# Local attention over a window of five: order, operands and engines of its stage rebuilt

## The chip, the core and the metric

The kernel runs on one core of a Trainium2 chip. The metric is the device time of one execution in microseconds (us). The engines are TensorE (PE, its weight loads PEld), VectorE (DVE), ScalarE (ACT), GpSimd (POOL) and SyncE (SP); each works through its own list in order, and they meet by semaphores.

## The reference

A decoder layer over 64 sequences of 64 tokens with 128 features: local attention over five neighbours, a gated linear-attention block (mLSTM) with a context, and two layers of causal attention with a gated feed-forward part. The change touches the first block only, which computes, on x normalised by mean and variance:

```python
q = proj(Wq, bq); k = proj(Wk, bk); v = proj(Wv, bv)      # 16 heads of 8 features
scores = einsum('bhqd,bhkd->bhqk', q, k) / sqrt(8)
band = (j >= i - 2) & (j <= i + 2)
attn = softmax(where(band, scores, -1e9), axis=-1)
out = einsum('bhqk,bhkd->bhqd', attn, v)
x = x + einsum('bsd,ed->bse', out, Wo) + bo
```

## The kernel before

The program has four phases: `window` (this block), `mlstm`, `causal` and `ffn`. In `run`, steps 0 to 9 of `window` come first, then `mlstm(0)`, then `window` 10 and 11, then `mlstm(1)` and what follows. Every engine walks the same list of steps, so the order in which an engine's work stands is the order in which the code of its `step` function is written.

`window` takes the 4096 tokens as 8 groups of 512 (4 tiles of 128). A step holds work of several groups at once: step i does the normalisation of group i, the projections of i-1, scores of i-2, probabilities of i-3 and the output of i-4. Within a group, tokens lie on the partitions for normalisation, softmax and residual, and features lie on the partitions for q, k, v and the five window products. The stations are, by line of before:

- VectorE takes statistics (L129, L132), ScalarE makes the reciprocal deviation; VectorE makes a_shift (L404); ScalarE writes a_h (L348).
- TensorE transposes h (L245), ScalarE copies hT (L315), TensorE projects q, k, v (L219), ScalarE copies them with bias (L331, L341, L359).
- The window products q * k at places 0 to 4 (L365): VectorE does places 0, 1, 2, GpSimd places 3, 4.
- TensorE folds the five products over the 8 features of a head into scores, 16 heads times 5 places on 80 partitions of one PSUM bank (L232), ScalarE copies scT (L322), TensorE transposes to tokens (L277).
- VectorE adds the mask (L419), takes the maximum (L422), subtracts (L425); ScalarE takes exp (L354); one step later VectorE sums (L384), inverts (L389), normalises (L394).
- TensorE transposes the probabilities (L285); ScalarE and VectorE split them into two rounded parts p_hi (L337) and p_lo (L430).
- For each place TensorE spreads the probabilities over the features (L225, L226; two PSUM banks in turn), VectorE multiplies by v (L372), GpSimd adds the five results in four sums in a row (L466) to a_attnT.
- TensorE multiplies by Wo (L266) and VectorE adds to X (L410); the bias bo has been added to X by GpSimd (L473).

A matmul of fp32 data shows as two records in the trace. The line L645 and L633 that the prediction also names are matmuls of `mlstm`, on parts of the array (64 rows by 64 columns, 32 by 64); L607 is another.

Of the kernel before, what the change touches and what calls it, by code (L numbers as in the profile page):

```python
# [150 lines left out]
def window(t, dram, sb, ps, sem):  # L151
# [4 lines left out]
    winfold = sb("winfold", [P, WIN, WIN * AH])  # L156
# [8 lines left out]
    prob = sb("a_prob", [P, GT, WIN, AH])  # L165
# [6 lines left out]
    acc = sb("a_acc", [P, WIN - 2, GN])  # L172
    attnT = sb("a_attnT", [P, GN])

# [7 lines left out]
    s_sc, s_masked, s_max, s_sub = sem("a_scores_done"), sem("a_masked"), sem("a_max_done"), sem("a_shifted")  # L182
# [4 lines left out]
    s_out, s_res, s_bias = sem("a_out_done"), sem("a_residual_done"), sem("a_bias_added")  # L187
# [6 lines left out]
    s_pads, s_cast = sem("a_pads_zeroed"), sem("a_winspread_ready")  # L194
    maskb = c("winmask").unsqueeze(1).broadcast_to([P, GT, WIN * AH])
    N = GROUPS
    LAG = 4
# [16 lines left out]
    def tensor(pe):  # L214
        def project(g, names):

            for n, w in names:
                wait(pe, (s_q, s_k, s_v)[n], g)
                pe.matmul(ps_qkv[:, n, :], t[w], hT[:, :], start=True, stop=True).then_inc(s_qkv, 1)  # L219

        def spread(g, places):

            for w in places:
                wait(pe, s_pv, WIN * g + max(w - 1, 0))
                pe.matmul(ps_spread[:, w % 2, :], winspread_r[:, w, :], p_hi[:, :], start=True, stop=False)  # L225
                pe.matmul(ps_spread[:, w % 2, :], winspread_r[:, w, :], p_lo[:, :],  # L226
                          start=False, stop=True).then_inc(s_spread, 1)

        def fold(places):

            for w in places:
                mm = pe.matmul(ps_turn[0:WIN * AH, :], winfold[:, w, :], prod[:, w, :],  # L232
                               start=(w == 0), stop=(w == WIN - 1), skip_group_check=True)
            return mm

        def step(i):
            if i == 0:
                pe.wait_ge(s_const, 16)
                pe.wait_ge(s_w, 16)
            if live(i, 1, N):  # L240
                g = i - 1
                pe.wait_ge(s_h, GT * (g + 1))
                wait(pe, s_scT, g - 1)
                for j in range(GT):
                    mm = pe.transpose(ps_turn[:, j * P:(j + 1) * P], h[:, j, :], c("ident"))  # L245
                mm.then_inc(s_turned, 1)
            if live(i, 4, N):
                spread(i - 4, (3,))
            if live(i, 4, N):
                spread(i - 4, (4,))  # L250
            if live(i, 2, N):
                g = i - 2
                pe.wait_ge(s_prod_d, 3 * (g + 1))
                pe.wait_ge(s_prod_p, 2 * (g + 1))
                pe.wait_ge(s_hT, g + 2 if live(i, 1, N) else N)
                if i == 2:
                    pe.wait_ge(s_fold_in, 16)
                fold((0, 1))
            if live(i, 2, N):
                fold((2, 3, 4)).then_inc(s_folded, 1)  # L260
            if live(i, 4, N):
                g = i - 4
                pe.wait_ge(s_acc, 4 * (g + 1))
                pe.wait_ge(s_plo, g + 1)
                for j in range(GT):
                    mm = pe.matmul(ps_out[:, j, :], attnT[:, j * P:(j + 1) * P], t["wo"],  # L266
                                   start=True, stop=True)
                mm.then_inc(s_out, 1)
            if live(i, 1, N):
                pe.wait_ge(s_hT, i)  # L270
                project(i - 1, ((0, "wq"),))
            if live(i, 2, N):
                g = i - 2
                pe.wait_ge(s_scT, g + 1)
                wait(pe, s_masked, g)
                for j in range(GT):
                    mm = pe.transpose(ps_score[:, j * WIN * AH:(j + 1) * WIN * AH], scT[:, j * P:(j + 1) * P],  # L277
                                      c("ident")[0:WIN * AH, 0:WIN * AH])
                mm.then_inc(s_sc, 1)
            if live(i, 3, N):  # L280
                g = i - 3
                pe.wait_ge(s_pn, g + 1)
                wait(pe, s_res, g)
                for j in range(GT):
                    mm = pe.transpose(ps_pT[:, j * P:(j + 1) * P],  # L285
                                      pnorm[:, j, :, :].rearrange("p w h -> p (w h)"), c("ident"))
                mm.then_inc(s_pturned, 1)
            if live(i, 1, N):
                project(i - 1, ((1, "wk"),))
            if live(i, 1, N):  # L290
                project(i - 1, ((2, "wv"),))
            if live(i, 3, N):
                pe.wait_ge(s_plo, i - 2)
                if i == 3:
                    pe.wait_ge(s_cast, 1)
                spread(i - 3, (0, 1))
            if live(i, 3, N):
                spread(i - 3, (2,))
        return step

    def scalar(act):
        def step(i):
# [8 lines left out]
            if live(i, 1, N):  # L311
                g = i - 1
                act.wait_ge(s_turned, g + 1)
                wait(act, s_qkv, 3 * g)
                act.activation(hT[:], ps_turn[:], ACT.Copy).then_inc(s_hT, 1)  # L315
            if live(i, 0, N):
                norm_rstd(act, nm, eps, i)
# [5 lines left out]
            if live(i, 1, N):  # L323
                g = i - 1
                if i == 1:
                    act.wait_ge(s_small, 16)
                    act.wait_ge(s_pads, 4)
                act.wait_ge(s_qkv, 3 * g + 1)
                wait(act, s_prod_d, 3 * g)
                wait(act, s_prod_p, 2 * g)  # L330
                act.activation(q[:], ps_qkv[:, 0, :].rearrange("p (s t) -> p s t", t=SEQ), ACT.Identity,  # L331
                               bias=t["abias"][:, 0:1]).then_inc(s_q, 1)
            if live(i, 3, N):
                g = i - 3
                act.wait_ge(s_pturned, g + 1)
                wait(act, s_spread, WIN * g)
                act.activation(p_hi[:], ps_pT, ACT.Copy).then_inc(s_phi, 1)  # L337
            if live(i, 1, N):
                g = i - 1
                act.wait_ge(s_qkv, 3 * g + 2)  # L340
                act.activation(kpad[:, :, HALF:HALF + SEQ],  # L341
                               ps_qkv[:, 1, :].rearrange("p (s t) -> p s t", t=SEQ), ACT.Identity,
                               bias=t["abias"][:, 1:2]).then_inc(s_k, 1)
            if live(i, 0, N):
                act.wait_ge(s_shift, i + 1)
                wait(act, s_turned, i)
                for j in range(GT):
                    act.activation(h[:, j, :], X[:, i * GT + j, :], ACT.Identity, bias=shift[:, j:j + 1],  # L348
                                   scale=nm.rstd[:, j:j + 1]).then_inc(s_h, 1)
            if live(i, 2, N):  # L350
                g = i - 2
                act.wait_ge(s_sub, g + 1)
                wait(act, s_pn, g)
                act.activation(prob[:], score[:], ACT.Exp, scale=float(AHD) ** -0.5).then_inc(s_exp, 1)  # L354
            if live(i, 1, N):
                g = i - 1
                act.wait_ge(s_qkv, 3 * g + 3)
                wait(act, s_pv, WIN * (g - 3))
                act.activation(vpad[:, g % 4, :, HALF:HALF + SEQ],  # L359
                               ps_qkv[:, 2, :].rearrange("p (s t) -> p s t", t=SEQ), ACT.Identity,  # L360
                               bias=t["abias"][:, 2:3]).then_inc(s_v, 1)
        return step

    def window_product(eng, w, s):
        eng.tensor_tensor(prod[:, w, :].rearrange("p (s t) -> p s t", t=SEQ), q[:], kpad[:, :, w:w + SEQ],  # L365
                          ALU.mult).then_inc(s, 1)

    def vector(dve):
        def weighted(g, w):

            dve.wait_ge(s_spread, WIN * g + w + 1)
            dve.tensor_tensor(pv[:, w, :].rearrange("p (s t) -> p s t", t=SEQ),  # L372
                              ps_spread[:, w % 2, :].rearrange("p (s t) -> p s t", t=SEQ),
                              vpad[:, g % 4, :, w:w + SEQ], ALU.mult).then_inc(s_pv, 1)

        def step(i):
            if live(i, 4, N):
                weighted(i - 4, 3)
            if live(i, 4, N):
                weighted(i - 4, 4)  # L380
            if live(i, 3, N):
                g = i - 3
                dve.wait_ge(s_exp, g + 1)
                dve.tensor_reduce(ssum[:], prob[:].rearrange("p j w h -> p j h w"), X_AXIS,  # L384
# [58 lines left out]
            if live(i, 3, N):  # L443
                weighted(i - 3, 1)
# [1253 lines left out]
```

## Time and profile before

| | before |
|---|---|
| three runs | 885.95, 889.39, 889.9 us |
| the profiled execution | 889.54 us, span 887.6 us |
| PE busy | 786.0 us (89%) |
| DVE busy | 694.6 us (78%) |
| ACT busy | 494.9 us (56%) |
| POOL busy | 561.9 us (63%) |
| mean granted clock of TensorE | 0.877 |

Busy shares are means over phases with different limits; a view cut by stretches of time tells more. A granted clock of 1.00 is 2.4 GHz, 0.50 is 1.2 GHz. "x10" behind a row is a count of instructions or records.

### The profile page before, as it was taken

To read this page: it belongs to the slowest core of one execution; us is meant where nothing else is said; L and a number is where in the kernel's file an instruction comes from. 1 tells how busy PE (TensorE), PEld (TensorE's weight loads), DVE (VectorE), ACT (ScalarE), POOL (GpSimd) and SP (SyncE) were. 2 spreads that over 40 slices of the span, in tenths; PEclk is the share of its full clock that TensorE was granted. 3 is DMA by queue.
4 is the path that set the end of the run, shared out by engine and by line. 5 is a ranking of instruction groups with operands and counts; after the bars stand their busy time and mean duration, and the time that the engine had idled before them with its cause. 6 is when DMAs were issued, how large, how long until landed. Compare 5 with 4: busy or idle time off the path is not lost.

```text
span 887.6 us, 23658 instructions
## 1 busy us (share of the span) xinstructions
PE 786.0 (89%) x8856; PEld 595.9 (67%) x8864; DVE 694.6 (78%) x1480; ACT 494.9 (56%) x1156; POOL 561.9 (63%) x566
## 2 busy tenths in 40 slices
PE   4788885599896799999999689999999999986996
PEld 1244443387784587878878567867888787865885
DVE  4588853477774899999999759869999999974994
ACT  4334311146563677777777544457777777763441
POOL 4276762233432788889888634548898988972441
PEclk8899885555555799999999979999999999996999
DMA  9200000011120000000000000000000000000011
GB/s 285 46 1 0 1 0 1 0 38 37 39 65 1 1 3 3 3 2 2 3 3 1 2 2 1 1 1 2 3 3 2 3 3 3 2 3 1 25 37 36
DMA packets 27839, 14.70 MB, mean 17 GB/s; under 512 B 17792, under 2 KB 25088, under 8 KB 27728
## 3 DMA queue, kind: packets, MB, share of 16 engines
q1 hardware_dynamic: 27056, 12.32, 5.3%
q8 instruction: 72, 1.18, 0.6%
q10 hardware_dynamic: 672, 0.88, 0.3%
q14 instruction: 39, 0.32, 0.1%
HBM read 11.10 MB, written 2.10 MB: 15 GB/s over the span
## 4 chain that ended last, share of the span: by engine, by line
POOL 35%; PE 28%; issue 20%; DVE 11%; ACT 5%; POOLq 1%; DMA 0%; DVEq 0%; ACTq 0%
POOL c_rot L1243 11%; POOL c_rsum L1253 10%; POOL c_pnorm L1234 7%; PE ps L232 4%; PE ps L1346 4%; PE ps L645 2%; PE ps L1321 2%; PE ps L1323 2%; PE ps L1322 2%; DVE a_prod L365 2%; POOL c_ssc L1228 2%; PE ps L219 2%; POOL a_acc L466 1%; PE ps L266 1%; POOL X L896 1%
## 5 line engine op out<-in xcount | busy, mean ns | idle before, releaser
L1253 POOL TENSOR_TENSOR c_rsum<-c_rcos,c_rsin 128x512 f32<-128x512 f32 x128 | 160.9, 1279 | 19.7 <-DVE c_rsin L1161 19.7
L1243 POOL TENSOR_TENSOR c_rot<-c_rsum,c_inv 128x512 f32<-128x512 f32 x128 | 130.8, 1042 | 7.5 <-ACT c_inv L1115 3.9
L1160 DVE TENSOR_TENSOR c_rcos<-ps,c_costab 128x512 f32<-128x512 f32 x128 | 87.9, 687 | 30.4 <-ACT c_sq L1090 29.9
L981 PE MATMUL ps<-wqkv_hi,c_x_hi 128*128 128x512 f32 x192 | 88.5, 461 | 10.9 <-DVE c_x_lo L1187 10.5
L1234 POOL TENSOR_TENSOR c_pnorm<-c_prob,c_sinv 128x512 f32<-128x512 f32 x64 | 66.7, 1042 | 40.1 <-DVE c_sinv L1200 40.1
L1090 ACT ACTIVATE c_sq<-ps 128x512 f32<-128x512 f32 x128 | 75.3, 589 | 26.0 <-PE ps L983 22.4
L1161 DVE TENSOR_TENSOR c_rsin<-ps,c_sintab 128x512 f32<-128x512 f32 x128 | 87.2, 681 | 0.0
L1096 ACT ACTIVATE c_qkT<-ps 128x512 f32<-128x512 f32 x128 | 76.1, 595 | 3.6 <-PE ps L1067 3.6
L1192 DVE TENSOR_REDUCE c_ss<-c_sq 128x16 f32<-128x1024 f32 x64 | 77.4, 1209 | 0.0
L982 PE MATMUL ps<-wqkv_lo,c_x_hi 128*128 128x512 f32 x192 | 76.9, 400 | 0.0
L983 PE MATMUL ps<-wqkv_hi,c_x_lo 128*128 128x512 f32 x192 | 76.8, 400 | 0.0
L1007 PEld LDWEIGHTS ps<-lwo,c_oT 128*128 128x128 f32 x512 | 68.2, 195 | 8.0 <-ACT c_oT L1145 3.0
L1067 PE MATMUL ps<-const,c_rot 128*128 128x128 f32 x512 | 69.0, 276 | 3.3 <-POOL c_rot L1243 2.7
L1007 PE MATMUL ps<-lwo,c_oT 128*128 128x128 f32 x512 | 69.6, 280 | 1.8 <-ACT c_oT L1145 1.6
L1474 POOL TENSOR_TENSOR f_rstd<-f_vareps,const 128x4 f32<-128x4 f32 x16 | 17.8, 1115 | 74.9 <-DVE f_vareps L1445 74.9
L1067 PEld LDWEIGHTS ps<-const,c_rot 128*128 128x128 f32 x512 | 58.0, 142 | 6.5 <-POOL c_rot L1243 5.5
L1131 ACT ACTIVATE c_pT<-ps 128x512 f32<-128x512 f32 x64 | 38.4, 599 | 36.8 <-PE ps L1052 36.8
L365 POOL TENSOR_TENSOR a_prod<-a_q,kpad 128x512 f32<-128x512 f32 x16 | 32.0, 2016 | 41.9 <-ACT kpad L341 35.3
L1197 DVE TENSOR_REDUCE c_ssum<-c_prob 128x8 f32<-128x512 f32 x64 | 43.3, 677 | 14.7 <-ACT c_prob L1139 14.7
L1052 PE MATMUL ps<-const,c_pnorm 128*128 128x128 f32 x256 | 43.7, 295 | 9.8 <-POOL c_pnorm L1234 9.8
L1378 ACT ACTIVATE f_gelu<-ps,ffncols 128x512 f32<-128x512 f32 (+1 forms) x48 | 33.0, 687 | 32.7 <-PE ps L1323 32.7
L232 PE MATMUL ps<-a_prod,winfold 128*80 128x512 f32 x80 | 46.3, 738 | 5.1 <-DVE a_prod L365 5.1
(181 smaller groups left out, 2012.1 us busy)
## 6 DMA issues: line engine op xcount, KB each, us to landing
b_ctxT<-in_ctxT SPq DMA_DIRECT2D x8, 256.0 KB, 3.0
ctxpad<-in_ctx SPq DMA_DIRECT2D x32, 64.0 KB, 2.6
out<-Y SPq DMA_DIRECT2D x8, 256.0 KB, 2.3
wqkv<-in_wqkv SPq DMA_DIRECT2D x2, 768.0 KB, 7.8
w<-in_w SPq DMA_DIRECT2D x2, 341.0 KB, 5.7
X<-in_x SPq DMA_DIRECT2D x2, 256.0 KB, 5.5
X<-in_x SPq DMA_DIRECT2D x1, 512.0 KB, 8.7
lwo<-in_lwo SPq DMA_DIRECT2D x2, 256.0 KB, 6.1
```

The source lines that it names most:

```text
L232: mm = pe.matmul(ps_turn[0:WIN * AH, :], winfold[:, w, :], prod[:, w, :], start=(w == 0), stop=(w == WIN - 1), skip_group_check=True)
L981: pe.matmul(out, x_hi[:, g % 2, :], w_hi[:, cols], start=True, stop=False)
L982: pe.matmul(out, x_hi[:, g % 2, :], w_lo[:, cols], start=False, stop=False)
L983: pe.matmul(out, x_lo[:, g % 2, :], w_hi[:, cols], start=False, stop=True).then_inc(s_qkv, 1)
L1007: mm = pe.matmul(ps_y, oT[:, x, :], t["lwo"][layer][:, x, :], start=(x == 0), stop=(x == LH // 2 - 1))
L1067: mm = pe.transpose(ps_qkT[n][:, x * P:(x + 1) * P], rot[:, 2 * y:2 * y + 2, :].rearrange("p s k -> p (s k)"), c("ident"))
L1160: dve.tensor_tensor(rcos[:, heads], qk[:, heads], costab[:, heads], ALU.mult).then_inc(s_rcos, 1)
L1161: dve.tensor_tensor(rsin[:, heads].rearrange("p h (u d) -> p h u d", u=2), halves[:, heads, ::-1, :], sintab[:, heads].rearrange("p h (u d ...
L1192: dve.tensor_reduce(ss[:], sq[:], X_AXIS, ALU.add).then_inc(s_ss, 1)
L1234: pool.tensor_tensor(pnorm[:], prob[:, g % 2], sinv[:].unsqueeze(2).broadcast_to([P, LH, SEQ]), ALU.mult).then_inc(s_pn, 1)
L1243: pool.tensor_tensor(rot[:, heads], rsum[:, heads], inv[:, heads].unsqueeze(2).broadcast_to([P, LH, LHD]), ALU.mult).then_inc(s_rot, 1)
L1253: pool.tensor_tensor(rsum[:, heads], rcos[:, heads], rsin[:, heads], ALU.add).then_inc(s_rsum, 1)
```

## The change

All of it lies in `window`, apart from waits of `mlstm` on semaphores with other names, one conversion moved from `mlstm` to `window` (ident16), and a constant.

- **Window products.** VectorE does places 0 and 1, reading q from PSUM and adding its bias in the same instruction; GpSimd does 2, 3 and 4. The q projection waits until VectorE has read the bank.
- **Fold.** The constant `winfold` has 32 columns for each place instead of 80; places 0 and 1 write partitions 0 to 31, 2 and 3 write 32 to 63, 4 writes 64 to 95. So each matmul uses 32 columns of the array.
- **Mask.** TensorE writes the mask into the score bank as a bf16 matmul with the identity, and adds the transposed scores on it.
- **Softmax.** VectorE reads the scores from PSUM; ScalarE writes exp back to the same PSUM bank; sums and normalisation follow in the same step.
- **Spread.** Each place uses the 32 rows of the array on which its probabilities lie (16 rows for place 4), in three turns: places 0 and 2, 1 and 3, 4, with two banks.
- **Sums and output.** GpSimd adds places 0 and 2, then 1 to that, and separately 3 and 4. TensorE multiplies both sums by Wo onto the same bank, on top of the bias, which it writes there first in two rounded parts.
- **Shifts** are four instructions of one element instead of one of four.
- The stations of one group stand in other steps and in another order.

```diff
-    winfold = sb("winfold", [P, WIN, WIN * AH])
+    winfold = sb("winfold", [P, WIN, 2 * AH])
...
+        def fold(g):
+            pe.wait_ge(s_prod_d, 2 * (g + 1))
+            pe.wait_ge(s_prod_p, 3 * (g + 1))
+            pe.wait_ge(s_hT, min(g + 2, N))
...
+            for w in (0, 2, 4, 1, 3):
+                at = w // 2 * 2 * AH
+                mm = pe.matmul(ps_turn[at:at + 2 * AH, :], winfold[:, w, :], prod[:, w, :], start=(w % 2 == 0),
+                               stop=(w % 2 == 1 or w == WIN - 1), skip_group_check=True)
...
+            pe.matmul(scores, t["ident16"][:], mask16[:].unsqueeze(1).broadcast_to([P, GT, WIN * AH]), start=True,
+                      stop=False, skip_group_check=True)
...
+            for part, start in ((p_hi, True), (p_lo, False)):
+                for w in SPREAD[n]:
+                    rows = slice(w // 2 * 2 * AH, min(w // 2 * 2 * AH + 2 * AH, WIN * AH))
+                    mm = pe.matmul(ps_spread[:, w // 2 % 2, :], winspread_r[rows, w, :], part[rows, :], start=start,
+                                   stop=not start, skip_group_check=True)
...
+            for part in (bo_hi, bo_lo):
+                pe.matmul(ps_out, first_row[:], part[:].unsqueeze(1).broadcast_to([P, GT, D]), start=part is bo_hi,
+                          stop=False, skip_group_check=True)
+            pe.wait_ge(s_acc, 3 * (g + 1))
+            for part in (acc[:, 1, :], attnT):
+                for j in range(GT):
+                    mm = pe.matmul(ps_out[:, j, :], part[:, j * P:(j + 1) * P], t["wo"], start=False,
+                                   stop=part is attnT, skip_group_check=True)
...
+                act.activation(scores, score[:].rearrange("p j w h -> p (j w h)"), ACT.Exp,
+                               scale=float(AHD) ** -0.5).then_inc(s_exp, 1)
...
+            dve.scalar_tensor_tensor(out=in_tokens(prod[:, w, :]), in0=in_tokens(ps_qkv[:, 0, :]),
+                                     scalar=t["abias"][:, 0:1], in1=kpad[:, :, w:w + SEQ],
+                                     op0=ALU.add, op1=ALU.mult).then_inc(s_prod_d, 1)
...
+            out, a, b, ready = ((acc[:, 0, :], pv[:, 0, :], pv[:, 2, :], 2), (acc[:, 1, :], acc[:, 0, :], pv[:, 1, :], 3),
+                                (attnT[:, :], pv[:, 3, :], pv[:, 4, :], 5))[n]
...
-                pool.tensor_tensor(group_rows(X, g), group_rows(X, g),
-                                   t["bo"].unsqueeze(1).broadcast_to([P, GT, D]), ALU.add).then_inc(s_bias, 1)
```

TensorE, one steady step, before: from the fold of a group to the next spreads. The names are tiles, "80x512" is the shape written, "x5" a count.

```order
L232 MATMUL ps<-a_prod,winfold 80x512 x5
L266 MATMUL ps<-w,a_attnT 128x128 x4
L219 MATMUL ps<-a_hT,w 128x512
L277 MATMUL ps<-const,a_scT 128x80 x4
L285 MATMUL ps<-const,a_pnorm 80x128 x4
L219 MATMUL ps<-a_hT,w 128x512 x2
```

TensorE, one steady step now, from the output product to the k projection; `a_bo_hi` and `a_bo_lo` are the parts of the bias, `a_acc` and `a_attnT` the two sums.

```order
L284 MATMUL ps<-a_bo_hi,a_first_row 128x512
L284 MATMUL ps<-a_bo_lo,a_first_row 128x512
L289 MATMUL ps<-w,a_acc 128x128 x4
L289 MATMUL ps<-w,a_attnT 128x128 x4
L224 MATMUL ps<-const,a_h 128x128 x4
L274 MATMUL ps<-a_p_hi,winspread_r 128x512 x2
L274 MATMUL ps<-a_p_lo,winspread_r 128x512 x2
L232 MATMUL ps<-a_hT,w 128x512
L242 MATMUL ps<-a_prod,winfold 32x512 x5
L274 MATMUL ps<-a_p_hi,winspread_r 128x512
L274 MATMUL ps<-a_p_lo,winspread_r 128x512
L262 MATMUL ps<-const,a_pnorm 80x128 x4
```

The output product has moved ahead of the transposes and of the fold of the same step, and it has eight matmuls of 128 columns and two of 512 where it had four.

VectorE, one steady step before, from the residual to the weighted values:

```order
L410 TENSOR_TENSOR X<-ps,X 128x512
L419 TENSOR_TENSOR a_score<-ps,const 128x320
L422 TENSOR_REDUCE a_smax<-a_score 128x64
L425 TENSOR_TENSOR a_score<-a_score,a_smax 128x320
L430 TENSOR_TENSOR a_p_lo<-ps,a_p_hi 80x512
L365 TENSOR_TENSOR a_prod<-a_q,kpad 128x512 x2
L372 TENSOR_TENSOR a_pv<-ps,vpad 128x512
L365 TENSOR_TENSOR a_prod<-a_q,kpad 128x512
L372 TENSOR_TENSOR a_pv<-ps,vpad 128x512 x4
```

VectorE, one steady step now, from the low part to the residual:

```order
L428 TENSOR_TENSOR a_p_lo<-ps,a_p_hi 80x512
L395 TENSOR_SCALAR a_shift<-an_meanvar,an_rstd 128x1 x4
L408 TENSOR_REDUCE a_smax<-ps 128x64
L402 SCALAR_TENSOR_TENSOR a_prod<-ps,small,kpad 128x512
L434 TENSOR_TENSOR a_pv<-ps,vpad 128x512
L413 TENSOR_TENSOR a_score<-ps,a_smax 128x320
L434 TENSOR_TENSOR a_pv<-ps,vpad 128x512
L402 SCALAR_TENSOR_TENSOR a_prod<-ps,small,kpad 128x512
L417 TENSOR_REDUCE a_ssum<-ps 128x64
L419 RECIPROCAL a_sinv<-a_ssum 128x64
L434 TENSOR_TENSOR a_pv<-ps,vpad 128x512
L439 TENSOR_TENSOR X<-ps,X 128x512
```

The low part now stands early in the step, products and weighted values alternate with the softmax, and the softmax of a group lies in one step; its normalisation (L424) and the fourth weighted value follow behind the last row.

## Rows read from the trace of the kernel before

**Rows 1.** Stretches: length, PE, PEld, DVE, ACT, POOL busy, clock, DMA share, GB/s.

```profile
18.88:125.40 106.52, 92.09 (x289) 43.47 (x290) 79.61 (x154) 39.33 (x83) 64.29 (x43) 0.88 0.09 18
125.40:137.40 12.00, 8.82 (x32) 4.08 (x31) 7.52 (x12) 1.66 (x3) 5.86 (x11) 0.93 0.00 0
137.40:149.60 12.20, 6.32 (x39) 5.60 (x40) 1.98 (x13) 3.48 (x10) 2.90 (x4) 0.50 0.01 1
149.60:170.52 20.92, 12.11 (x34) 7.58 (x33) 9.01 (x14) 0.59 (x1) 7.60 (x6) 0.50 0.00 0
```

**Rows 2.** The same view of two single steps, output product to output product.

```profile
69.01:83.32 14.31, 12.45 (x47) 6.18 (x47) 12.86 (x26) 6.02 (x13) 10.60 (x8) 1.00 0.00 0
83.32:98.87 15.55, 14.12 (x48) 6.96 (x49) 13.43 (x27) 6.52 (x15) 11.76 (x8) 0.89 0.01 2
```

**Rows 3.** Chain of waits through the first of them: start, us, what.

```profile
69.01 1.16 PE ps L266 x8
...
73.47 3.79 POOL a_prod L365 x2
...
77.70 1.28 POOL a_acc L466
...
81.94 1.34 POOL a_attnT L466
```

**Rows 4.** Groups by line, VectorE: count, busy us, mean ns, idle before.

```profile
L372 DVE TENSOR_TENSOR a_pv<-ps,vpad 128x512 f32<-128x512 f32 x40 | 26.6, 684 | 7.7 <-PE ps L226 7.6
L365 DVE TENSOR_TENSOR a_prod<-a_q,kpad 128x512 f32<-128x512 f32 x24 | 23.9, 1028 | 1.9 <-ACT kpad L341 1.9
L1413 DVE SCALAR_TENSOR_TENSOR f_gated<-ps,ffncols,f_gelu 128x512 f32<-128x512 f32 x32 | 23.8, 744 | 14.1 <-PE ps L1323 10.8 <-ACT f_gelu L1378 3.3
...
L129 DVE BATCH_NORM_STATS2 an_stats<-X 128x6 f32<-128x128 f32 x32 | 6.9, 275 | 7.0 <-DMA X<-in_x 7.0
...
L422 DVE TENSOR_REDUCE a_smax<-a_score 128x64 f32<-128x320 f32 x8 | 5.6, 704 | 0.3
...
L389 DVE RECIPROCAL a_sinv<-a_ssum 128x64 f32<-128x64 f32 x8 | 4.4, 553 | 0.3
...
L425 DVE TENSOR_TENSOR a_score<-a_score,a_smax 128x320 f32<-128x320 f32 x8 | 3.9, 492 | 0.3
...
L132 DVE BATCH_NORM_AGGREGATE an_meanvar<-an_stats 128x2 f32<-128x6 f32 x32 | 3.0, 158 | 0.3
```

**Rows 5.** Single lines: duration in ns min/median/max, first and last start.

```profile
L365 POOL TENSOR_TENSOR a_prod<-a_q,kpad x16: 1272/1730/2581, 14.8 to 122.1; 128x512 f32<-128x512 f32 x16
...
L404 DVE SCALAR_TENSOR_TENSOR a_shift<-an_meanvar,an_rstd x8: 161/576/1865, 6.4 to 98.2; 128x4 f32<-128x4 f32 x8
```

**Rows 6.** Timeline of TensorE at clock 1.00: start, us, instructions merged.

```profile
64.10 4.46 PE L232 MATMUL ps<-a_prod,winfold 128*80 128x512 f32 x10
69.01 1.16 PE L266 MATMUL ps<-w,a_attnT 128*128 128x128 f32 x8 [0.46 <-POOL a_attnT L466]
70.00 1.02 PE L219 MATMUL ps<-a_hT,w 128*128 128x512 f32 x2
...
71.14 0.60 PE L285 MATMUL ps<-const,a_pnorm 128*80 128x128 f32 x4
...
74.09 0.39 PE L226 MATMUL ps<-a_p_lo,winspread_r 80*128 80x512 f32 x1
74.32 0.40 PE L225 MATMUL ps<-a_p_hi,winspread_r 80*128 80x512 f32 x1
```

**Rows 7.** The same view at clock 0.50, in the drain and in the next stage.

```profile
153.90 2.07 PE L266 MATMUL ps<-w,a_attnT 128*128 128x128 f32 x8 [2.69 <-POOL a_attnT L466]
...
193.00 1.29 PE L633 MATMUL ps<-b_qT,b_ctxT 32*64 32x64 f32 x64
...
195.73 3.63 PE L645 MATMUL ps<-ctxpad,b_weight 64*64 64x33 f32 x64
```

**Rows 8.** Chain of waits in the next stage, at clock 0.50.

```profile
175.86 0.33 PE ps L607 x4
```

More of the change, by code:

```diff
@@ L214, in tensor @@
     def tensor(pe):
[L215 to L234, printed above, removed]
+        def turn(g):
+            pe.wait_ge(s_h, GT * (g + 1))
+            wait(pe, s_scT, g - 1)
+            for j in range(GT):
+                mm = pe.transpose(ps_turn[:, j * P:(j + 1) * P], h[:, j, :], c("ident"))
+            mm.then_inc(s_turned, 1)
@@ new lines, in probs_turn, with spread @@
+        def probs_turn(g):
+            pe.wait_ge(s_pn, g + 1)
+            wait(pe, s_res, g - 1)
+            for j in range(GT):
+                mm = pe.transpose(ps_pT[:, j * P:(j + 1) * P],
+                                  pnorm[:, j, :, :].rearrange("p w h -> p (w h)"), c("ident"))
+            mm.then_inc(s_pturned, 1)
+        def spread(g, n):
+            if g == 0 and n == 0:
+                pe.wait_ge(s_cast, 1)
+            pe.wait_ge(s_plo, g + 1)
+            wait(pe, s_pv, (WIN * g, WIN * g + 2, WIN * g + 3)[n])
+            for part, start in ((p_hi, True), (p_lo, False)):
[3 more added lines that the diff above has]
+                                   stop=not start, skip_group_check=True)
+            mm.then_inc(s_spread, 1)
@@ new lines, in output @@
+        def output(g):
+            pe.wait_ge(s_plo, min(g + 2, N))
+            if g == 0:
+                pe.wait_ge(s_made, 5)
+            wait(pe, s_res, g)
+            for part in (bo_hi, bo_lo):
[3 more added lines that the diff above has]
+            for part in (acc[:, 1, :], attnT):
+                for j in range(GT):
+                    mm = pe.matmul(ps_out[:, j, :], part[:, j * P:(j + 1) * P], t["wo"], start=False,
+                                   stop=part is attnT, skip_group_check=True)
+            mm.then_inc(s_out, 1)
@@ L272, in step @@
[L272 to L298, printed above, removed]
+            if live(i, 3, N):
+                spread(i - 3, 0)
+            if live(i, 4, N):
+                output(i - 4)
@@ L352, in step @@
                 act.wait_ge(s_sub, g + 1)
[L353 to L361, printed above, removed]
@@ L368, in vector, with stats, shifts @@
+        return step
     def vector(dve):
+        over = lambda a: a.unsqueeze(2).broadcast_to([P, GT, WIN, AH])
+        in_tokens = lambda a: a.rearrange("p (s t) -> p s t", t=SEQ)
+        def stats(g):
+            for n, (lo, hi) in enumerate(XPARTS):
+                if lo == g:
+                    dve.wait_ge(s_x[n], 16)
+            norm_stats(dve, nm, X, g)
+        def shifts(g):
+            dve.wait_ge(nm.s_rstd, g + 1)
+            wait(dve, s_h, GT * g)
+            for j in range(GT):
+                dve.tensor_scalar(shift[:, j:j + 1], nm.meanvar[:, j, 0:1], nm.rstd[:, j:j + 1], -1.0, ALU.mult,
+                                  ALU.mult).then_inc(s_shift, 1)
@@ L388, in step @@
[L388 to L389 removed]
+                weighted(i - 3, 0)
+            if live(i, 2, N):
+                shifted(i - 2)
             if live(i, 3, N):
[L391 to L395 removed]
@@ L1640, in shape_constants @@
     spread = spread.reshape(WIN * AH, WIN, P)
-    return out, spread, spread.transpose(2, 1, 0)
+    fold = np.zeros((P, WIN, 2 * AH), np.float32)
+    for w in range(WIN):
+        fold[p, w, w % 2 * AH + p // AHD] = 1.0
+    return out, spread, fold
 def kernel(**inputs):
```

299 lines of the change are left out of this document (153 added, 146 removed).

## The prediction

> **What bounds the kernel now.** I read the page first: its slices of busy share and granted clock show where the program changes character. The diff touches only the first stage, local attention, so I cut the span at the first and the last fold (L232) and at the first and second statistics of the next stage [rows 1]. The window stage with its drain takes 170.5 of 887.6 us; the other 717 us run the same code in both kernels. Four stretches matter: 106.52 us from fold to fold, seven steps of 15.2 us each; 12.00 us from the last fold to the next stage's first statistics; 12.20 us in which that stage's first step runs alone; and 20.92 us in which steps 10 and 11 of the window finish the last two groups. The granted clock is 0.88 in the first of these and 0.50 in the last two.
>
> Next, one undisturbed step at clock 1.00, from one output product to the next: 14.31 us, of which VectorE is busy 12.86, TensorE 12.45, GpSimd 10.60 [rows 2]. VectorE is busy 90% of it. The chain of waits of that step [rows 3] runs through GpSimd all the same: output product, q and k projections and their copies, two window products on GpSimd (3.79), then a chain of four dependent sums (1.28 to 1.34 each), and the next output product. So two limits stand close together: GpSimd's serial sums and VectorE's sheer work.
>
> VectorE's rows [rows 4] show why it is so full. The weighted values, one operand in PSUM and one in SBUF, take 684 ns, 40 times, although GpSimd works beside them. The window products, both operands in SBUF, are of the same size and take 1028 on the mean; the little a_shift takes 161 to 1865 ns, and GpSimd's own products spread from 1272 to 2581 [rows 5]. The two engines hold each other up wherever VectorE reads two SBUF operands.
>
> **The change, part by part.**
>
> VectorE, one group in a steady step. It loses one of three window products and the mask addition, and, with the softmax read straight from PSUM, all large instructions with two SBUF operands. What is left, each from the busy column over eight groups [rows 4]: statistics 0.86 and their aggregation 0.38; five weighted products 3.33; the low part and the residual, of the same size, 0.68 each; two reductions 1.40; reciprocal 0.55; subtraction and normalisation 0.49 each, 0.98; two window products of the form of L1413 (PSUM, column, SBUF) at 744 ns, 1.49. The four new shifts of one element have no row: by four aggregations they cost 0.38, by the median of a_shift (576 ns each [rows 5]) 2.3. I take 0.38, the nearest in size, with nothing gained below it. Sum 10.7 us against 12.86 before.
>
> GpSimd: the bias addition goes, one sum of four goes, one product comes. Three products at 1.3 to 1.7 [rows 5] and three sums at 1.28 make 7.7 to 9.0 us: off the path, and the four sums in a row become two that wait for early products and one behind the last.
>
> ScalarE does the same copies in another order, about 6 us of each step [rows 2]. Exp now writes PSUM, which no row shows: I take it like VectorE's subtraction of the same size, 0.5 (lower end 0.4, upper 0.7 by the 512-wide rows), and at either end VectorE has a product to do meanwhile. The new set-up on GpSimd (mask, bias parts, identity) runs while TensorE waits for the first inputs; if it were late it would cost up to 2 us once, and it can gain nothing.
>
> TensorE. At full clock a 512-column fp32 record comes every 0.43 us, an f32r one every 0.23, four transposes take 0.60, and eight output records take 0.99 to the next start [rows 6]. Per step: two sets of transposes 1.2; three projections 2.6; token scores with the added mask 0.6 (like a set of transposes); bias 0.46 and sixteen output records 1.98, twice as many as now; spread and fold by how far tiles in different array positions overlap. One after the other, ten spread records take 2.3 and ten fold records 4.3: sum 13.4. The later stage has a measure of overlap [rows 7]: 64 records of 64 columns on eight 32x64 positions take 1.29 us, 64 records of only 33 columns on two positions take 3.63, both at clock 0.50. With two positions the spread comes in pairs, 1.4. The fold's five matmuls of two records, each second record waiting for its first and the neighbour starting beside it, make six slots instead of ten, 2.6. Sum 10.8.
>
> New waits. The output product stands between the first spread and the next group's transposes, and holds these, and behind them the q projection and the fold, until the last sum. The q projection waits for VectorE's second product, which now reads q in PSUM: it ends 7.0 us into VectorE's step, and hT is ready at 7.1. Followed once round, last sum, output (2.4), transposes (0.6), hT copy (0.6), q projection (0.9), fold (2.6), last spread, transposes and k projection (0.5, 0.6, 1.0) and k copy (0.7) make 9.9, under the work of either engine. Work bounds the step, not this chain. With the 90% that VectorE reaches now, a step is 10.7 / 0.90 = 12.0 us. Late steps will lose something to half-clock stretches, as the step of 15.55 does now [rows 2]; the first three, with fewer groups in flight, give it back.
>
> The path, stretch by stretch [rows 1]:
> - First fold about 0.6 us later, as the q projection of group 1 stands ahead of it (0.86 at full clock, part of it beside a wait). Seven steps of 12.0 instead of 15.2: 84.0 instead of 106.5. Saved 21.9.
> - Last fold to the next stage's statistics: VectorE has 3 us left of its step and then eleven instructions, 8 to 9 us with one wait for the low part of group 6. 11.7 instead of 12.0, saved 0.3.
> - The next stage's first step: same code, saved nothing.
> - The drain. Softmax of group 7 is one step earlier, so step 10 begins with its low part. At clock 0.50, with output records every 0.21 [rows 7]: weighted product and low part 1.4, spread pair 0.9, output of group 6 with bias 4.3, spread pair 1.2, weighted product 0.7, last spread 1.2 (the residual goes beside it), weighted product 0.7, last sum 1.3, sixteen output records 3.7, residual 0.7: 16.1, and 0.4 for hops, 16.5 instead of 20.9. Saved 4.4. The output waits for all three sums, so no half of it moves ahead.
>
> Sum 26.6 us. The profiled execution took 889.5 us (887.6 span and 1.9 around); the median of the runs is 889.4. 889.5 - 26.6 = 862.9, so I predict **863 us**. Its own range: steps of 11.2 (5% lost) give 858, a drain as TensorE's rows allow another 3; the upper price of the shifts gives steps of 14.1 and 878. 853 to 873 holds most of it.
>
> **Rivals.**
>
> Changes of tile shape cost time. Four 32x64 records of 16 columns between full-width work take 0.33 us in the chain [rows 8], while [rows 7] gives 20 ns per record, less than 0.1 in all: up to 0.27 is the change. A steady step has seven changes (spread, output, spread, projection, fold, spread, transposes). At 0.13 each at full clock TensorE has 11.7 us instead of 10.8 and the step is 11.7 / 0.90 = 13.0: 7 us more, **870**. Against it: the row is at half clock and may hold a load of weights. The Trainium skill, TensorEngine Tiling (Array Packing), section Tiling Modes, says that changing the tiling mode, not just the tile, drains the engine. By that rule this rival holds and the time is 870; the trace agrees only in so far as that one row is longer than its records.
>
> The tiles do not overlap, since these 512-column records are not those of [rows 7]. TensorE then has 13.4 us and bounds the step: 13.4 to 14.7, the latter with the 91% that it reaches in the step of 15.55 [rows 2]. 7 x 14.0 = 98 saves 7.9, the next stretch 0.3, and the drain loses 2 of its 4.4: **879**.
>
> The other side: the clock stays low. After the window TensorE is at 0.50 although it is packed with small tiled records [rows 1, 7], and the change puts narrow tiles in the place of the full-width fold, the longest dense piece of a step. The 10.8 us of full-clock work then bound the step at 10.8 / c. Break-even with the savings of the tail is a step of 15.8 us, c = 0.68; below that the kernel is slower, and at 0.50 throughout a step is 21.6 and the time **930**. Against it: from fold to fold the clock averages 0.88 now [rows 1], and projections and output still stream full width.
>
> That the sums only give way to another wait is possible too. The low part, 2 us into VectorE's step, has 0.7 us of slack behind fold, transposes and ScalarE's copy; a slip there of 2 us in each step costs 14 us, **877**, still not the old time.
>
> **How the numbers follow.** Forecast 0.55, tile changes 0.14, no overlap 0.13, low part late 0.05, low clock 0.13 (0.09 slower, 0.04 near the old time). A difference of 0.5% is 4.4 us, about what the three runs differ by (885.95 to 889.9). Faster 0.87, same 0.04, slower 0.09. The range goes from 852, just below the forecast's own end, to 880, over the middle of the no-overlap case; outside lie the low clock, part of the no-overlap case and a little below.
>
> **What would show it.** Steps from output to output near 12 us with VectorE busy over 85% of them; no window product of VectorE above 0.8 us and GpSimd's near 1.3 to 1.5; a fold that takes under 3 us at full clock (4.3 says no overlap); the next stage's first statistics near 115 us and their second set near 144; a granted clock above 0.8 in the steps. Gaps ahead of spreads and fold in which nothing is waited for would speak for the tile changes. I am wrong if the steps are above 13 us with VectorE and TensorE both under 80%: then a wait that I took to be covered bounds them.

## Result and profile after

The changed kernel takes 848.9 us (median of four runs, 847.8 to 849.1) beside 887.7 for the kernel before on the same chip: ratio 0.956, 95% interval 0.953 to 0.959. The profiled execution took 848.75 us, its span is 846.6; TensorE is busy 91% of it, VectorE 79%, ScalarE 59%, GpSimd 64%, the mean granted clock is 0.892. I had forecast 863 with a range of 852 to 880: the direction was right, the time lies below the range.

The stretches of [rows 1], cut at the same events, in the trace of after (length; PE, PEld, DVE, ACT, POOL busy; clock; DMA share; GB/s):

```profile
19.02:92.18 73.16, 70.65 (x371) 36.85 (x370) 57.05 (x149) 40.35 (x84) 45.03 (x37) 0.98 0.12 24
92.18:102.79 10.61, 9.12 (x59) 5.63 (x57) 9.07 (x17) 1.63 (x3) 5.90 (x11) 1.00 0.00 0
102.79:115.20 12.41, 6.12 (x40) 5.14 (x38) 2.19 (x14) 3.97 (x11) 1.65 (x3) 0.55 0.00 1
115.20:130.62 15.42, 11.20 (x46) 8.74 (x46) 5.34 (x9) 0.00 (x0) 5.09 (x4) 0.61 0.00 0
```

From first to last fold 73.2 us instead of 106.5, 1.4 less up to the next stage's statistics, 0.2 more in its first step, 5.5 less in the drain. With the first fold 0.1 later that is 39.9 of the 40.8 us between the two profiled executions. The other 0.9 falls behind 130.62 and I have no cause for it.

The first of these stretches by steps, fold to fold:

```profile
19.02:26.78 7.76, 6.57 (x30) 2.71 (x30) 4.27 (x12) 5.51 (x12) 3.56 (x3) 1.00 0.99 196
26.78:36.73 9.95, 8.73 (x42) 3.71 (x41) 7.42 (x23) 6.02 (x13) 4.87 (x5) 0.95 0.10 17
36.73:49.07 12.34, 12.31 (x63) 6.37 (x62) 9.36 (x26) 6.15 (x13) 7.56 (x7) 0.90 0.00 1
49.07:60.24 11.17, 11.14 (x62) 6.18 (x61) 9.75 (x27) 6.15 (x13) 7.37 (x7) 1.00 0.01 1
60.24:71.42 11.18, 11.15 (x63) 6.19 (x62) 9.76 (x27) 6.16 (x13) 7.37 (x7) 1.00 0.01 1
71.42:82.59 11.17, 11.14 (x63) 6.18 (x62) 9.75 (x27) 6.15 (x13) 7.35 (x7) 1.00 0.01 1
82.59:92.18 9.59, 9.59 (x57) 5.50 (x56) 6.75 (x13) 4.20 (x7) 6.94 (x6) 1.00 0.00 0
```

In [rows 2] TensorE was busy 12.45 of 14.31 us. Now it is busy 11.14 of 11.17, and VectorE 9.75. The first two steps and the last, with fewer groups in flight, hold less TensorE work (6.57, 8.73 and 9.59 us) and are shorter. Part of the 33 us is the clock: before had 0.81 to 0.91 in five of its seven steps, after has 1.00 in five. What raised it, no run isolates.

The chain of waits of one steady step (start, us, what), where [rows 3] ran through GpSimd:

```profile
56.28 1.78 PE ps L289 x16
58.06 0.44 PE ps L224 x4
58.50 0.66 PE ps L274 x2
...
59.19 1.12 PE ps L232 x2
60.31 1.84 PE ps L242 x10
62.15 0.65 PE ps L274 x2
62.80 0.56 PE ps L262 x4
63.37 0.86 PE ps L232 x2
64.23 0.14 PE ps L251
64.36 0.85 PE ps L254 x8
65.22 0.90 PE ps L232 x2
66.12 0.67 PE ps L274 x4
66.79 0.67 PE ps L284 x2
```

Every piece is TensorE's: output (L289), transposes (L224), spreads (L274), projections (L232), fold (L242), probabilities (L262), mask and scores (L251, L254), bias (L284). There is no wait of any length between them. That is the theory to be tested: **in the steady step TensorE's own work is the bound, one for one.** The rival is my forecast's: VectorE, or the loop of waits, sets the step, and TensorE has room.

### The profile page after: what moved, and what is told of

It reads as the page before. It is cut to its first block, busy times and chain, and to the rows that moved or that the text cites. A ratio compares the mean times of both kernels' runs of the same rounds, so it can differ in the third digit from the quotient of the medians.

```text
span 846.6 us, 23975 instructions
## 1 busy us (share of the span) xinstructions
PE 766.6 (91%) x8976; PEld 593.0 (70%) x8984; DVE 666.9 (79%) x1488; ACT 496.0 (59%) x1156; POOL 539.8 (64%) x562
## 4 chain that ended last, share of the span: by engine, by line
POOL 34%; PE 31%; issue 20%; DVE 8%; ACT 5%; POOLq 1%; DMA 0%; DVEq 0%; ACTq 0%
POOL c_rot L1283 11%; POOL c_rsum L1293 10%; POOL c_pnorm L1274 7%; PE ps L1386 4%; PE ps L232 3%; PE ps L1361 3%; PE ps L686 3%; PE ps L1362 2%; PE ps L1363 2%; PE ps L289 2%; PE ps L242 2%; POOL c_ssc L1268 2%; PE ps L274 2%; POOL X L937 1%; PE ps L1395 1%
## 5 line engine op out<-in xcount | busy, mean ns | idle before, releaser
L1119 PEld LDWEIGHTS ps<-c_pT,c_v 64*64 64x64 f32 x2048 | 38.9, 139 | 17.0 <-ACT c_pT L1171 15.6
L1021 PEld LDWEIGHTS ps<-wqkv_hi,c_x_hi 128*128 128x128 f32 x192 | 37.0, 193 | 19.2 <-DVE c_x_lo L1227 10.0
```

What stands on the lines that cost most here:

```text
L1021: pe.matmul(out, x_hi[:, g % 2, :], w_hi[:, cols], start=True, stop=False)
```

## Experiments

Times are medians, ratios are to the kernel before on the same chip. The kernel before took 886.3 to 888.9 us on these chips, so times of different runs compare to some 2 us; the steps are read from the traces. "Step" is fold to fold at clock 1.00.

### On the changed kernel

**Fold untiled.**

```diff
-                mm = pe.matmul(ps_turn[at:at + 2 * AH, :], winfold[:, w, :], prod[:, w, :], start=(w % 2 == 0),
+                mm = pe.matmul(ps_turn[0:WIN * AH, :], winfold[:, w, :], prod[:, w, :], start=(w == 0),
```

> The changed kernel with the fold as before: each place writes all 80 columns, one after the other. Theory (TensorE's own work bounds the steady step, 11.17 us, without a gap): the fold grows from 1.84 us to ten records of 0.43, 4.3, and all of the 2.4 us more lands in the step: steady steps of 13.6, the first two steps take it partly into their idle 1.2 us each, so some 15 us in all, 864. Rival (VectorE's work over its share bounds the step, as I predicted; TensorE has room): 0 to 3 us, at most 852.

Measured 869.2 us, ratio 0.978 (0.975 to 0.981). A steady step, and the fold in its chain:

```profile
56.19:69.82 13.63, 13.61 (x62) 7.30 (x61) 9.75 (x27) 6.15 (x13) 7.34 (x7) 1.00 0.00 0
```
```profile
56.35 4.29 PE ps L241 x10
```

The fold grew by 2.45 us and the step by 2.46, with VectorE's 9.75 unchanged. The total is 20 us up, 5 more than expected. The first step accounts for 2.6 of them: it took 11.56 instead of 7.76, at a clock of 0.88, where I had counted 1.2 more. The rest is not located; the profiled execution, at 866.8, was the shortest of the four.

**Spread untiled.**

```diff
-                    mm = pe.matmul(ps_spread[:, w // 2 % 2, :], winspread_r[rows, w, :], part[rows, :], start=start,
+                    mm = pe.matmul(ps_spread[:, w // 2 % 2, :], winspread_r[:, w, :], part[:, :], start=start,
```

> The changed kernel with spreads over all 80 rows (the added rows multiply zeros), so no small row tiles. Theory (a change of tile shape costs about 0.2 us beside the records): pairs go from 0.66 to four records of 0.23, 0.92; the lone place 4 from 0.65 to 0.46; the projection behind a spread from 1.12 to the 0.86 of the others. Net between -0.1 and +0.2 per step, the time within 1.5 us of the changed kernel's 848.9. Rival (no price for changes, 0.66 is simply how far two tiles overlap): pairs +0.26 each, the rest unchanged, +0.5 per steady step, +3 us in all.

Measured 848.5 us, ratio 0.955 (0.952 to 0.958); steps of 11.12 and 11.11. The chain of one step (spread is L273 here, bias L283, projection L232, probabilities L262):

```profile
53.40 0.93 PE ps L273 x4
54.33 0.46 PE ps L283 x2
...
57.01 0.94 PE ps L273 x4
57.94 0.88 PE ps L232 x2
...
60.66 0.66 PE ps L273 x2
61.32 0.44 PE ps L262 x4
```

The pairs lose their overlap, 0.66 to 0.94. What follows them gets back to its bare length: bias 0.67 to 0.46, projection 1.12 to 0.88, probabilities 0.56 to 0.44. So leaving the small row tiles costs 0.12 to 0.24 us each, 0.57 a step, as much as the overlap gains. The lone place 4 stays at 0.66 although its two records take 0.46: the likely reason is the change from the fold's column tiles, which is still ahead of it (no run has neither tiling). The rival's 0.5 us per step did not come.

**One output product.** A fourth sum on GpSimd, eight output records instead of sixteen.

```diff
-                                (attnT[:, :], pv[:, 3, :], pv[:, 4, :], 5))[n]
+                                (acc[:, 2, :], acc[:, 1, :], pv[:, 3, :], 4), (attnT[:, :], acc[:, 2, :], pv[:, 4, :], 5))[n]
...
-            for part in (acc[:, 1, :], attnT):
+            for part in (attnT,):
```

> The changed kernel with one more sum on GpSimd (four per group) and so one output product of eight records in place of two with sixteen. Theory: the step loses 0.89 us, 11.17 to 10.3; five full steps 4.5, the drain, at half clock, two products of 1.8 us, of which the last surely lies on the path: 6 to 8 us in all, 841 to 843. GpSimd's last sum ends 3.3 us ahead of the product that reads it, so the added 1.28 us is covered. Rival (the sums in a row are the chain again): the output waits, steps of 11.2 to 12.5, slower by up to 8 us.

Measured 842.4 us, ratio 0.949 (0.946 to 0.952), apart from the changed kernel's interval.

```profile
56.82:67.11 10.29, 10.27 (x55) 5.30 (x54) 9.49 (x27) 6.16 (x13) 8.67 (x7) 1.00 0.01 2
```

The step lost the 0.89 us of eight records, and GpSimd's 1.28 more was covered. This part of the change was a loss: its gain, a shorter chain of sums, went to a chain that no longer bounded.

**Bias by GpSimd.**

```diff
-            for part in (bo_hi, bo_lo):
-                pe.matmul(ps_out, first_row[:], part[:].unsqueeze(1).broadcast_to([P, GT, D]), start=part is bo_hi,
...
+                pool.tensor_tensor(group_rows(X, i - 3), group_rows(X, i - 3),
+                                   t["bo"].unsqueeze(1).broadcast_to([P, GT, D]), ALU.add).then_inc(s_bias, 1)
```

> The changed kernel with the output bias added to X by GpSimd, as before, in place of two TensorE records of 512 columns per group. Theory: the step loses the 0.67 us that these two records take, 11.17 to 10.5 (VectorE's 9.8 is then near), five full steps give 3.4 us, 845. GpSimd's 1.3 us more per step fits in its idle time between the sums. Rival 1 (TensorE not the bound): no change. Rival 2 (GpSimd's addition delays its sums or products): steps above 11.2, slower by up to 5 us.

Measured 845.5 us, ratio 0.951 (0.948 to 0.955), steps of 10.70. In this run, which starts all four tiles of the output with the first sum before it adds the second, the two sums do not reach the output in full. The next run takes both sums tile by tile and has them whole.

> The changed kernel with the output bias added by GpSimd, as in the earlier run of that edit, but with the two output products taken tile by tile instead of sum by sum. Theory: the same 10.70 us per steady step as there (the two bias records and one change of tile shape go, 0.67, and the change from spread to output comes back, 0.21), 845 to 846. Rival (the order of the output records matters by itself): more than 0.2 us off in the step.

Measured 845.2 us, ratio 0.953 (0.950 to 0.955), steps of 10.69 and 10.70. The step lost 0.47, not 0.67: the bias records cost 0.46, and the change of shape that had been counted to them (0.21) moved to the output behind them (1.99 instead of 1.78 in the chain of the run before). The intervals of the times overlap with the changed kernel's; the gain is read from the step.

**Both.**

```diff
-                pe.matmul(ps_out, first_row[:], part[:].unsqueeze(1).broadcast_to([P, GT, D]), start=part is bo_hi,
...
-            for part in (acc[:, 1, :], attnT):
+            for part in (attnT,):
...
```

> The changed kernel with four sums on GpSimd and one output product, and the output bias added to X by GpSimd. Theory: TensorE's work falls from 11.17 to 9.8 us (0.89 and 0.47, each as it was measured alone), VectorE has 9.8, GpSimd 7.5 + 2 x 1.28 = 10.1. Now all three are equally full, and the step no longer follows TensorE: 10.1 to 10.4 against 10.28 with one output product alone, the time 840 to 843. Rival (TensorE still bounds alone): 9.8 per step, 838 to 839.

Measured 844.4 us, ratio 0.951 (0.949 to 0.954).

```profile
46.44:56.57 10.13, 9.78 (x52) 4.93 (x51) 9.47 (x27) 6.11 (x13) 9.76 (x9) 1.00 0.00 1
```

The one wait of TensorE in that step, in its timeline (start, us, what, and in brackets the idle time before it and what ended it):

```profile
54.86 0.50 PE L272 MATMUL ps<-a_p_hi,winspread_r 32*128 32x512 f32 x2 [0.35 <-DVE a_pv L427]
```

TensorE's work fell to 9.78 as the sum said, the step only to 10.13: for the first time it is longer than TensorE's work, by the 0.35 us in which a spread waits for a weighted product of VectorE. The whole run is no better than with one product alone, and above the 840 to 843 expected. Here the one-for-one rule ends, with TensorE, VectorE and GpSimd between 9.5 and 9.8.

**q from SBUF.** VectorE's two products with both operands in SBUF again.

```diff
-            dve.scalar_tensor_tensor(out=in_tokens(prod[:, w, :]), in0=in_tokens(ps_qkv[:, 0, :]),
+            dve.tensor_tensor(in_tokens(prod[:, w, :]), q[:], kpad[:, :, w:w + SEQ], ALU.mult).then_inc(s_prod_d, 1)
```

> The changed kernel with VectorE's two window products reading q from SBUF again, both operands there. Theory (TensorE bounds the step with 11.17 us; VectorE has 9.8, GpSimd 7.5): VectorE's products grow from 0.74 to about 1.0, some of GpSimd's from 1.27 to 1.7 or more, and the step stays within 0.1 of 11.17: the time within 2 us of 848.9. Rival (VectorE at about 90% is what bounds, as I predicted): 0.5 to 1 us in each steady step, 852 to 856.

Measured 852.1 us, ratio 0.960 (0.957 to 0.963). A steady step:

```profile
50.90:62.06 11.16, 11.13 (x62) 6.18 (x61) 10.53 (x27) 6.15 (x13) 8.25 (x7) 1.00 0.01 1
```

Groups by line (48 to 90 us), of this run and then of the changed kernel: count, busy us, mean ns, idle before.

```profile
L402 DVE TENSOR_TENSOR a_prod<-a_q,kpad 128x512 f32<-128x512 f32 x8 | 10.3, 1286 | 0.0
L485 POOL TENSOR_TENSOR a_acc<-a_pv 128x512 f32<-128x512 f32 x4 | 6.9, 1722 | 0.0
```
```profile
L402 DVE SCALAR_TENSOR_TENSOR a_prod<-ps,small,kpad 128x512 f32<-128x512 f32 x7 | 5.2, 742 | 0.0
L487 POOL TENSOR_TENSOR a_acc<-a_pv 128x512 f32<-128x512 f32 x3 | 3.8, 1276 | 0.0
```

Products of 1286 ns instead of 742, a GpSimd sum beside them of 1722 instead of 1276, VectorE busy 94% of the step: and the step is unchanged. VectorE does not set it. The total is some 3 us up, over the theory's 2 and at the rival's lower end, and the intervals of the two kernels overlap; so it is the steady steps, 11.16 and 11.17, that decide. In the profiled execution the first fold comes 0.75 later and the first two steps are longer (8.47 and 10.95 instead of 7.76 and 9.95, the second at a clock of 0.90 instead of 0.95). So the two engines do slow each other, and the change cures it, but in the final arrangement it is nearly free.

**Place 4 untiled, on the kernel with one product.**

```diff
-                    rows = slice(w // 2 * 2 * AH, min(w // 2 * 2 * AH + 2 * AH, WIN * AH))
+                    rows = slice(0, WIN * AH) if n == 2 else slice(w // 2 * 2 * AH, w // 2 * 2 * AH + 2 * AH)
```

> The changed kernel with four sums on GpSimd and one output product (10.28 us per step, 842.4), and place 4 alone spread over all 80 rows, so that its shape no longer differs from the probabilities' transposes behind it. Theory (a change of shape costs about 0.2 us): the transposes behind it fall from 0.56 to 0.44, the spread itself stays at 0.66: 10.16 per step, 0.6 us less in all, 842, not to be told from 842.4 by the times. Rival (no price): no change in the step, 10.28.

Measured 842.0 us, ratio 0.949 (0.947 to 0.951).

```profile
46.44:56.60 10.16, 10.13 (x55) 5.38 (x54) 9.48 (x27) 6.16 (x13) 8.59 (x7) 1.00 0.00 1
```

10.16, as forecast from one change of shape fewer. By the times it equals the kernel with one product; either beats both kernels.

### On the kernel before

These ask what the pieces are worth without the new arrangement.

**Fold on 32 columns.**

```diff
-                mm = pe.matmul(ps_turn[0:WIN * AH, :], winfold[:, w, :], prod[:, w, :],
+                mm = pe.matmul(ps_turn[at:at + 2 * AH, :], winfold[:, w, :], prod[:, w, :], start=(w % 2 == 0),
...
-                fold((0, 1))
...
-                fold((2, 3, 4)).then_inc(s_folded, 1)
+                fold((0, 2, 4, 1, 3)).then_inc(s_folded, 1)
```

> The kernel before with one edit: the fold on 32 columns for each place, as in the changed kernel. Theory (before, the step's loop runs through GpSimd's products and its four sums, and TensorE waits): the fold shrinks from 4.46 to 1.9 us, but the steady step stays at 14.3; only the late steps, where the chain ran through a fold of 6 us at half clock, may give 1 to 2 us each: 0 to 6 us in all, 883 to 889. Rival (TensorE's work made the old step too): 2.4 us in each of seven steps, 872.

Measured 881.0 us, ratio 0.993 (0.991 to 0.996): 5.6 us, where the same edit is worth 20 in the changed kernel. But behind the first step (10.23) the steps run at clocks of 0.75 to 0.86 and between 13.4 and 16.4 us, so this run alone doesn't say that the steady step stayed.

**q from PSUM.**

```diff
-                window_product(dve, 0, s_prod_d)
-                window_product(dve, 1, s_prod_d)
+                from_psum(dve, 0)
+                from_psum(dve, 1)
...
-                window_product(dve, 2, s_prod_d)
+                from_psum(dve, 2)
```

> The kernel before with one edit: VectorE's three window products read q from PSUM and add its bias themselves, so that no VectorE product has two operands in SBUF. Theory (the two engines hold each other up, and GpSimd's two products, 4.26 us where 2.55 would do, lie on the step's loop): GpSimd's products fall to 1.27 each, the steady step from 14.3 to 12.6-13, the whole by 7 to 12 us, to 877-882. Rival (the slow products do not set the step): below 2 us.

Measured 876.7 us, ratio 0.988 (0.986 to 0.991). GpSimd's products fell to 1285 ns and the total by 10 us, as expected; the step to 13.63, less than expected:

```profile
69.00:82.63 13.63, 12.43 (x47) 6.18 (x46) 12.18 (x26) 6.03 (x13) 8.91 (x8) 1.00 0.00 0
```

**Both of these.**

```diff
+                from_psum(dve, 0)
...
+                mm = pe.matmul(ps_turn[at:at + 2 * AH, :], winfold[:, w, :], prod[:, w, :], start=(w % 2 == 0),
```

> The kernel before with the two edits of the last two runs on it: VectorE's products read q from PSUM, and the fold uses 32 columns for each place. With q from PSUM alone the steady step was 13.63 us at full clock, its chain went through the four sums, output, projections, the low part and the weighted products, and not through the fold. Theory: 2.4 us less TensorE work changes nothing in that step: 13.4 to 13.7, the whole 874 to 877 against 876.7. Rival (TensorE's work counts here too): 11.2 to 12.4 per step, 862 to 868.

Measured 871.0 us, ratio 0.982 (0.979 to 0.985).

```profile
80.41:94.05 13.64, 9.99 (x47) 5.07 (x47) 12.20 (x26) 6.03 (x13) 8.91 (x8) 1.00 0.00 1
```

TensorE's work fell by 2.44 us and the step stayed at 13.64: in the old order TensorE has room. The total is below my 874 all the same: the first step, where the fold stands on the path, went from 11.88 (at a clock of 0.87) to 7.96 (1.00). I had looked at the steady step only, the error of the prediction once more.

**With the sums in two parts.**

```diff
-                sums = [acc[:, 0, :], acc[:, 1, :], acc[:, 2, :], attnT[:, :]]
+                for out, a, b, ready in ((acc[:, 0, :], pv[:, 0, :], pv[:, 1, :], 2),
+                                         (acc[:, 1, :], acc[:, 0, :], pv[:, 2, :], 3),
+                                         (attnT[:, :], pv[:, 3, :], pv[:, 4, :], 5)):
...
```

> The kernel of the run beside it (before, q from PSUM, fold on 32 columns) with the sums in two parts and two output products, in the old order of stations. Theory (the four sums in a row are on the loop): three sums instead of four take 1.28 us from it and the second output product gives back 0.9: 13.2 to 13.3 per step, 2 to 4 us less in all, 872 to 874; the rest up to the changed kernel's 11.17 then belongs to the new order of the stations. Rival (the order counts for little, the pieces do it): 11.2 to 11.8 per step, 855 to 862.

Measured 869.9 us, ratio 0.981 (0.977 to 0.984): not to be told from the run beside it. Three steps:

```profile
51.98:64.84 12.86, 10.86 (x56) 5.96 (x55) 11.49 (x26) 6.02 (x13) 7.79 (x7) 1.00 0.00 0
64.84:78.43 13.59, 11.59 (x55) 6.45 (x54) 11.73 (x26) 6.02 (x13) 8.37 (x8) 0.93 0.00 1
78.43:92.71 14.28, 13.18 (x56) 6.80 (x55) 10.92 (x25) 6.02 (x13) 7.30 (x6) 0.83 0.00 1
```

Where the clock is 1.00 the step falls by 0.8 to 12.86; in the steps behind it the clock is 0.93 and 0.83, and they give it back. What lowers it is not shown: TensorE waits 2 us of the step of 12.86, but 3.6 us of each of two steps of the run beside it, which stay at 1.00. So three of the pieces together, in the old order, bring 16 us of the 39. The other 22 or so come with the new order and the edits that were not tried in the old one (mask on TensorE, softmax out of PSUM, the third product on GpSimd, spread tiles, bias); the split among these stays open. Nor do the parts add up: the rest of the change without the tiled fold gives 20 us (869.2 beside 888.9), the tiled fold alone 5.6, together 39.

## Why the prediction was wrong, and where it was right

**The step that failed** is "with the 90% that VectorE reaches now, a step is 10.7 / 0.90 = 12.0 us" and its use, "seven steps of 12.0": 84.0 against 73.2 measured, 10.8 of the 14 us missed. It failed in two ways.

- *Seven equal steps* made 8.7 of it. The two filling steps and the emptying one took 7.76, 9.95 and 9.59, 27.3 together, where I wrote 36.0. I carried over the shape of before, whose first two steps are as long as those behind them, to a step which I had just said is bound by work; and work shrinks with the groups. In before the equal length is the clock's doing, at least in part: 0.82 and 0.86 in the first two steps, 1.00 in the fourth and fifth. Steps 1, 2 and 5 of before, fold to fold:

```profile
18.88:34.34 15.46, 10.88 (x24) 3.94 (x25) 8.09 (x16) 5.41 (x12) 5.70 (x4) 0.82 0.59 120
34.34:49.21 14.87, 13.44 (x38) 6.02 (x39) 9.98 (x23) 6.13 (x13) 5.32 (x3) 0.86 0.00 1
78.42:92.72 14.30, 12.42 (x48) 6.18 (x47) 12.85 (x26) 6.02 (x13) 10.60 (x8) 1.00 0.00 0
```

  In the old order, too, where a loop of waits bounds the full step, the first steps are shorter at clock 1.00: the second with q from PSUM took 12.45 where a full one takes 13.63, the first with both pieces 7.96 where a full one takes 13.64.

```profile
29.35:41.80 12.45, 11.36 (x38) 5.33 (x39) 8.87 (x22) 6.14 (x13) 4.45 (x4) 1.00 0.01 1
```
```profile
17.73:25.69 7.96, 5.66 (x24) 2.20 (x25) 4.91 (x13) 5.42 (x12) 3.72 (x4) 1.00 1.01 225
```

  The setting-off against half-clock stretches ("the first three ... give it back") did not come either: of the full steps one lost something (12.34, clock 0.90).
- *The wrong engine and a share* made 2.1. The four full steps took 45.9 instead of 48.0. TensorE bounds them, at 100%; there was no reason to divide by a share that VectorE reached in a loop of waits. The run with q from SBUF shows it: VectorE 0.8 us fuller, at 94%, the step the same. My sign for it, VectorE busy over 85% of a step, came true (9.75 of 11.17 is 87%) and told nothing.

The terms of the two sums:

- VectorE 10.7 against 9.75. The durations themselves add up to 10.56 in a step; but an instruction's row runs on into the next. In the timeline of VectorE (start, us):

```profile
59.81 0.68 DVE L439 TENSOR_TENSOR X<-ps,X 128x512 f32<-128x512 f32 x1
60.41 0.48 DVE L424 TENSOR_TENSOR a_pnorm<-ps,a_sinv 128x320 f32<-128x320 f32 x1
60.80 0.68 DVE L434 TENSOR_TENSOR a_pv<-ps,vpad 128x512 f32<-128x512 f32 x1
61.40 0.86 DVE L129 BATCH_NORM_STATS2 an_stats<-X 128x6 f32<-128x128 f32 x4
```

  A product of 0.68 holds the engine for 0.60. I compared a sum of durations with a busy time in which overlaps count once. The Trainium skill, Perfetto Trace Analysis, section Optimizing Scalar/DVE Operations, says that a profiled instruction shows its data-access overhead at about twice what it holds the engine, since the write-acknowledgement half overlaps with the next instruction. The trace agrees that they overlap, with 0.08 or 0.09 us for these rows. Among the terms, the shifts took 0.56 (I took 0.38), the two reductions, now out of PSUM, 0.97 (1.40).
- TensorE 10.8 against 11.17, right by luck: fold 1.84 where I took 2.6 (its ten records start three, three, two and two at a time, some 0.44 apart: four slots, not six), output 1.78 (1.98), transposes 1.0 (1.2); but spread 1.98 (1.4), token scores with mask 0.99 (0.6), bias 0.67 (0.46), projections 2.88 (2.6).
- These excesses of spread, bias and projection are the rival "changes of tile shape cost time": 0.12 to 0.24 us a change, about 1.1 in a step, where it said 0.95. The spread's run shows 0.57 of it, behind the spreads. The spreads' own excess is not a want of overlap: a pair takes 0.66 or 0.67, place 4 alone 0.65, against 0.46 for two records. The Trainium skill, TensorEngine Tiling (Array Packing), section Tiling Modes, says that the engine drains when the tiling mode changes. The runs show that time is lost there; whether by a drain or by a load of weights, they do not separate. The rival's 870 us did not come, since the fold was smaller and nothing is to be divided by 0.90.

The other rivals fell. Tiles do overlap (the untiled fold costs 2.45 us). The clock did not fall, it rose to 0.98 between the folds. The low-clock rival has something in it all the same: in the old order the narrow fold alone took the fourth and fifth step from a clock of 1.00 to 0.84, while with q from PSUM as well the last three steps stood at 1.00; what decides it is open. VectorE waits 0.5 us in a step for the low part's input, and TensorE, which bounds, doesn't wait behind it.

Right were: work, not the loop, bounds the new step; VectorE's products at 742 ns and GpSimd's near 1.25 us once no product of VectorE reads twice from SBUF; the next stage's first step the same (12.4 against 12.2); the drain's order (15.4 against 16.5, its mean clock 0.61 where I had counted with 0.50). The last fold's stretch took 10.6 (11.7), the first fold came 0.1 late instead of 0.6.

## What to carry to other kernels

Decide first whether a step is bound by a loop or by work, and size the filling and emptying steps apart, at the clock that they run at: they were shorter here under either bound. When a change moves the bound from a loop of waits to one engine's work, the busy shares of before are no measure of what can be reached; add up the new bound engine's rows by the pitch at which they start, its changes of tile shape included, and the edits that paid for the old loop (here the second output product) become candidates to take back. The same edit was worth 5.6 us under the old bound and 20 under the new one, so pieces that fail alone are not yet refuted.

## Of the hardware, not expected

- Between row-tiled and full-width matmuls TensorE lost 0.12 to 0.24 us at clock 1.00, so that two overlapping pairs of 512-column f32r records gained nothing net.
- Five fp32 matmuls of 32 columns by 512 on three column positions took 1.84 us, five of 80 columns 4.29.
- A reduction of 128x320 out of PSUM took 480 to 492 ns; out of SBUF, before, the sum took 691 and the maximum 704 [rows 4]. The runs don't say why.
